# Values of two pairs in one stretch every second round of an attention kernel

## The chip, the cores and the metric

The kernel runs on one core of one Trainium2 chip. The metric is the device time of one execution in microseconds (us); the median of 3 runs before the change is 1143.32 us (1143.23 to 1143.61). The engines are named as in the profile: PE (TensorE matmul), PEld (TensorE weight load), DVE (VectorE), ACT (ScalarE), POOL (GpSimd), SP (SyncE, which issues the DMAs).

## The reference

x has 32 sequences of 256 tokens with 128 features. The block is a pre-norm attention followed by a pre-norm feed-forward part, in fp32:

```python
h = silu(layernorm(x) @ W1.T + b1) @ W2.T + b2      # 128 -> 128 -> 128
q, k, v = split(h @ Wg.T + bg)                      # 16 heads of 64
dots = einsum(q, k) * 64 ** -0.5
dots = where(j >= i + 64, -inf, dots)               # keys up to 63 ahead are seen
x = x + einsum(softmax(dots), v) @ Wo.T + bo
x = x + gelu(layernorm(x) @ w1 + b1) @ w2 + b2      # 128 -> 512 -> 128
```

## The kernel before

The attention runs over 16 groups of two sequences (512 tokens). A group has 8 rounds (`unit`, u = 0 to 7); round u computes the scores of pair u, that is of two heads. The group loop is unrolled for the first and the last group and runs as a hardware loop for the 14 between. After the groups the feed-forward part follows, 16 chunks of 512 tokens.

Every matrix product is split: an operand is kept as a high part and a low part (`q_hi`, `q_lo`), and `split_product` (L214 to L216) issues three matmuls. Each result in PSUM is so evacuated twice: ACT writes the high part, and DVE subtracts to make the low part (L1094).

The order is written out by hand for each engine; the engines meet by semaphores. In round u the PE does: `scores` of pair u for sequence b = 0 and 1 (L636, contraction over 64 rows, the two heads side by side, shape 64*128 in the profile); `values` of pair u-2 (L669, 64 output columns for each head, shape 128*64); the products k and q of pair u+1 (128*128); `transposes` of the probabilities of pair u-1, for b = 0 (6) and b = 1 (7) (L646, L650); one `out_projection` of pair u-3; and then the round's entries of the table `TASKS`: blocks of v for this or the next group ("v"), and the four stages that prepare the next group's h ("tx", "m1", "m2") and close the group before ("ty").

PSUM has 8 banks. Four hold scores and, later, the transposed probabilities; `pv_ps` holds the values, `o_ps` the output projection summed over 8 pairs, and `ring` is two banks that k, q, v and the tasks share. `home` says which of the two an entry takes, `held` who was there last, and `free` makes the PE wait until that one was evacuated: for v by ACT (`v_ready`), for k and q by DVE's low part (`k_ready`, `q_ready`).

The chain of one round on the other engines: DVE takes the row maxima of the scores (L1123), ACT the exponentials (L888), DVE the inverse of the row sums (L1132), POOL multiplies (`normalise`, L410), the PE transposes in the next round, and ACT (L918) and DVE (L1188, L1191) copy the result into `probs_t`, which the values read. ACT writes the values to `o_f32` (`values_out`, L879), POOL splits them into `o_hi` and `o_lo` (`values_parts`, L417, L420). In before, ACT's order in a round is: exponentials b = 0, `values_out`, k_hi, q_hi, copy b = 0, exponentials b = 1 first head, copy b = 1, exponentials b = 1 second head, and the block of v. DVE's is: row maxima b = 0 and b = 1, inverse sums b = 0, a task's work (in round 0 the `moments` of the next group's layer norm, L1099 and L1104), k_lo, q_lo, copies, inverse sums b = 1. The PE's scores of round u+1 wait for q_lo and k_lo of pair u+1 and for the copies out of their banks.

Of the kernel before, what the change touches and what calls it, by code (L numbers as in the profile page):

```python
# [32 lines left out]
F32 = mybir.dt.float32  # L33
# [35 lines left out]

PROBS_OFF = ((0, 2 * KEYS[0]), (KEYS[0], 2 * KEYS[0] + KEYS[1]))  # L70
# [12 lines left out]
def preln_block(nc, x, w1t, w2t, wgt, wot, fw1, fw2, biases, out):  # L83
    ctx = ExitStack()
    with ctx:
# [13 lines left out]
        work = sb("work", [P, 12 * 512])  # L99
# [3 lines left out]
        probs = work[:, 0:8 * 512].rearrange("p (r c) -> p r c", r=4)  # L103
        probs_t = work[:, 8 * 512:12 * 512].rearrange("p (h c) -> p h c", h=2)
# [40 lines left out]
        f_first_parts = [(h_hi[:, :], h_lo[:, :]), (hs_hi[:, :], hs_lo[:, :])] + f_parts[2:]  # L145
# [100 lines left out]
        FIRST_V_PS = (pv_ps, o_ps)  # L246
# [9 lines left out]
        def seq(b):  # L256
# [36 lines left out]
        MOMENTS_AT, NORMAL_AT, SILU_AT, PARTS_AT, SWAP_AT, Y_AT = 0, 1, 4, 5, 7, 3  # L293
# [85 lines left out]
        def _(pool):  # L379
# [33 lines left out]
            def values_parts(pair, p):  # L413
# [3 lines left out]
                pool.tensor_scalar(o_hi[:, p % 2, :], o_f32[:, :], 1.0, 1.0, ALU.mult,  # L417
                                   ALU.mult).then_inc(o_hi_ready, 1)
                pool.wait_ge(o_hi_ready, pair + 1)
                pool.tensor_tensor(o_lo[:, p % 2, :], o_f32[:, :], o_hi[:, p % 2, :].bitcast(F32),  # L420
# [19 lines left out]
            def unit(it, u, first, last):  # L440
# [91 lines left out]
            group(GROUPS - 1, last=True)  # L532
            values_parts(GROUPS * PAIRS - 2, PAIRS - 2)
# [13 lines left out]
        def _(pe):  # L547
            def free(task):

                kind, it, i = task  # L550
                if kind == "v":
                    pe.wait_ge(v_ready, it * 8 + i + 1 - V_FIRST)
                elif kind in "qk":
# [99 lines left out]
            def values(it, p, first):  # L653
# [7 lines left out]
                if not (first and p == 0):  # L661
                    pe.wait_ge(o_f32_ready, pair)
# [73 lines left out]
            def unit(it, u, first, last, held):  # L736
# [11 lines left out]
                if last and u == PAIRS - 1:  # L748
                    f_transpose_x(1)
# [685 lines left out]
```

## Time and profile before

| what | value |
|---|---|
| median of 3 runs | 1143.32 us |
| the profiled execution: device time | 1143.71 us |
| its span, first to last instruction | 1141.8 us |
| PE busy | 1132.6 us (99%) |
| PEld busy | 933.9 us (82%) |
| ACT busy | 1017.0 us (89%) |
| DVE busy | 902.4 us (79%) |
| POOL busy | 858.9 us (75%) |
| granted TensorE clock | 1.000 over the span |

The shares are of the span. The ends of matmuls are modelled, so the PE's busy share says that matmuls were in flight, not that the array was full. The groups' loop fills the stretch from 14.9 to about 1021 us, with a last round after that; the feed-forward part follows up to the end. DMA moves 11.58 MB at 10 GB/s on average and is nearly idle between 90 us and the last tenth of the span.

### The profile page before, as it was taken

How to read it: one execution, taken by the hardware profiler on the slowest of the kernel's cores; microseconds unless marked ns; L12 is line 12 of the kernel's file. 1: busy time of each engine (PE TensorE's matmuls, PEld its weight loads, DVE VectorE, ACT ScalarE, POOL GpSimd, SP SyncE). 2: the span in 40 equal slices, each digit the busy share in tenths (PEclk: the TensorE clock that was granted, in tenths of full speed). 3: DMA queues.
4: the chain of work that ended last, by engine and by line, in shares of the span. 5: the costliest groups of instructions: out<-in, count | busy, mean ns of one | idle time of the engine just before them, and what ended most of it. 6: DMA issues, size and time to landing. Idle time of an engine off the chain costs nothing.

```text
span 1141.8 us, 32975 instructions
## 1 busy us (share of the span) xinstructions
PE 1132.6 (99%) x9553; PEld 933.9 (82%) x9553; DVE 902.4 (79%) x3537; ACT 1017.0 (89%) x3076; POOL 858.9 (75%) x1691
## 2 busy tenths in 40 slices
PE   8999999999999999999999999999999999999998
PEld 7788888888888888888888888888888888877887
DVE  8877787778778778777787777877777787887996
ACT  7988898888989898888989888988899898989997
POOL 5997978778787878788887878788787878784220
PEclk9999999999999999999999999999999999999999
DMA  6200000000000000000000000000000000000111
GB/s 190 57 2 3 2 0 0 0 0 0 0 0 0 0 0 0 0 0 0 0 0 0 0 0 0 0 0 0 0 0 0 0 0 0 1 2 10 38 45 56
DMA packets 13123, 11.58 MB, mean 10 GB/s; under 512 B 673, under 2 KB 10401, under 8 KB 13089
## 3 DMA queue, kind: packets, MB, share of 16 engines
q1 hardware_dynamic: 13088, 11.16, 3.3%
q8 instruction: 17, 0.28, 0.1%
q14 instruction: 18, 0.14, 0.0%
HBM read 6.96 MB, written 4.19 MB: 10 GB/s over the span
## 4 chain that ended last, share of the span: by engine, by line
PE 94%; ACT 3%; DVE 2%; issue 0%; DVEq 0%
PE bank L669 18%; PE bank L636 17%; PE bank L214 15%; PE bank L650 14%; PE bank L215 13%; PE bank L216 13%; ACT work L888 1%; PE bank L646 1%; DVE work L1123 1%; PE bank L677 1%; PE bank L601 1%; PE bank L566 1%; PE bank L701 1%; PE bank L783 0%; ACT k_hi L879 0%
## 5 line engine op out<-in xcount | busy, mean ns | idle before, releaser
L888 ACT ACTIVATE work<-work,row_min 128x192 f32<-128x192 f32 (+1 forms) x1024 | 485.1, 478 | 104.2 <-DVE row_min L1123 103.4
L410 POOL TENSOR_SCALAR work<-work,inv_sum 128x256 f32<-128x256 f32 (+2 forms) x1024 | 439.1, 443 | 134.7 <-DVE inv_sum L1132 132.9
L1123 DVE CUSTOM_DVE_ANT_0 work<-bank,mask 128x192 f32<-128x192 f32 (+1 forms) x512 | 169.5, 387 | 78.1 <-PE bank L636 75.0
L669 PE MATMUL bank<-work,v 128*64 128x256 f32 (+1 forms) x2048 | 222.0, 359 | 0.0
L650 PE MATMUL bank<-ident,work 128*128 128x128 f32 x1536 | 202.5, 272 | 0.0
L888 ACT ACTIVATION_READ_ACCUMULATOR work<-work,row_min 128x1 f32 x1024 | 197.2, 193 | 0.0
L650 PEld LDWEIGHTS bank<-ident,work 128*128 128x128 f32 x1536 | 178.8, 140 | 15.1
L669 PEld LDWEIGHTS bank<-work,v 128*64 128x64 f32 x2048 | 135.7, 136 | 59.8 <-issue 0.7
L420 POOL TENSOR_TENSOR o_lo<-o_f,o_hi 128x512 fp32r<-128x512 f32 x128 | 165.7, 1294 | 10.7
L1123 DVE CUSTOM_DVE_ANT_0 work<-bank,mask_turned 128x192 f32<-128x192 f32 (+1 forms) x512 | 168.6, 386 | 0.0
L636 PE MATMUL bank<-k_hi,q_hi 64*128 64x192 f32 (+1 forms) x1024 | 156.5, 301 | 1.5 <-DVE q_lo L1094 0.7
L636 PE MATMUL bank<-k_lo,q_hi 64*128 64x192 f32 (+1 forms) x1024 | 143.3, 275 | 0.0
L636 PE MATMUL bank<-k_hi,q_lo 64*128 64x192 f32 (+1 forms) x1024 | 143.1, 274 | 0.0
L1094 DVE SCALAR_TENSOR_TENSOR k_lo<-bank,bias,k_hi 128x512 fp32r<-128x512 f32 (+1 forms) x129 | 95.6, 741 | 59.4 <-ACT k_hi L879 59.4
L1188 DVE COPY work<-bank 128x384 f32<-128x384 f32 x256 | 129.5, 547 | 0.6 <-PE bank L650 0.6
L918 ACT COPY work<-bank 128x384 f32<-128x384 f32 x256 | 121.1, 473 | 0.2 <-PE bank L650 0.2
L636 PEld LDWEIGHTS bank<-k_hi,q_hi 64*128 64x128 f32 x1024 | 97.7, 186 | 27.2 <-issue 8.8
L214 PE MATMUL bank<-both_hi,w_hi 128*128 128x512 f32 (+1 forms) x271 | 116.7, 431 | 0.8 <-DVE xnt_lo L1093 0.6
L405 POOL TENSOR_SCALAR work<-work,inv_sum 64x64 f32<-64x64 f32 x256 | 80.7, 315 | 35.9 <-DVE inv_sum L1132 35.1
L215 PE MATMUL bank<-both_lo,w_hi 128*128 128x512 f32 (+1 forms) x271 | 103.5, 382 | 0.0
L216 PE MATMUL bank<-both_hi,w_lo 128*128 128x512 f32 (+1 forms) x271 | 103.4, 381 | 0.0
L1132 DVE RECIPROCAL inv_sum<-row_sum 128x4 f32<-128x4 f32 x256 | 45.3, 177 | 72.9 <-ACT work L888 72.8
(151 smaller groups left out, 2498.2 us busy)
## 6 DMA issues: line engine op xcount, KB each, us to landing
out<-x_all SPq DMA_DIRECT2D x15, 256.0 KB, 2.3
x_all<-in_wgt SPq DMA_DIRECT2D x2, 448.0 KB, 4.9
x_all<-in_wgt SPq DMA_DIRECT2D x2, 256.0 KB, 4.2
late_raw<-in_wot SPq DMA_DIRECT2D x1, 512.0 KB, 6.3
late_raw<-in_fw SPq DMA_DIRECT2D x2, 256.0 KB, 6.8
x_all<-in_x SPq DMA_DIRECT2D x2, 128.0 KB, 2.2
x_all<-in_x SPq DMA_DIRECT2D x1, 256.0 KB, 6.4
out<-x_all SPq DMA_DIRECT2D x2, 128.0 KB, 1.9
```

What stands on the lines that cost most here:

```text
L214: eng.matmul(out_ap, w[0], a[0], start=first, stop=False)
L215: eng.matmul(out_ap, w[0], a[1], start=False, stop=False)
L216: return eng.matmul(out_ap, w[1], a[0], start=False, stop=last)
L410: last = pool.tensor_scalar(a, a, scale, 1.0, ALU.mult, ALU.mult)
L420: pool.tensor_tensor(o_lo[:, p % 2, :], o_f32[:, :], o_hi[:, p % 2, :].bitcast(F32), ALU.subtract).then_inc(o_ready, 1)
L636: last = pe.matmul(dst, q[head, queries], own, start=n == 0, stop=n == 2)
L650: last = pe.transpose(s_ps[b][hd][:, to:to + P], own[:, at:at + P], ident[:, :])
L669: last = pe.matmul(dst, v[:, 2 * b + j, head:head + HEAD_DIM], src, start=j == 0, stop=j == 1)
L888: last = act.activation(a, a, ACT.Exp, bias=row_min[:, s % 4, n:n + 1], scale=-1.0, accum_out=row_sum[:, s % 4, n:n + 1])
L918: act.copy(probs_t[:, 0, slice(*PT_COPIED[b])], s_ps[b][0][:, slice(*T_SPAN[b])]).then_inc(pt_ready[0], 1)
L1123: last = dve.tensor_tensor_reduce(out=probs[:, s % 4, PROBS_OFF[hd][i]:PROBS_OFF[hd][i] + KEYS[i]], in0=s_ps[s % 2][hd][:, M_OFF[i]:M_OFF[ ...
L1188: last = dve.tensor_copy(probs_t[:, 1, slice(*PT_COPIED[b])], s_ps[b][1][:, slice(*T_SPAN[b])])
```

## The change

Values move from every round to the odd rounds: an odd round u computes first the values of pair u-3, into bank `ring[0]`, and then those of pair u-2, into `pv_ps`. An even round has none. `probs_t` gets a second buffer (by the pair's parity) and `o_hi`, `o_lo` four in place of two; `work` grows for that from 12 x 512 to 8 x 896 columns. The output projection stays at one per round and takes the pair four back. In even rounds it stands between the two sets of transposes. The `TASKS` table, the assignment to the two ring banks, and the rounds of silu, its parts and the projection's evacuation are set anew; the moments stand at the end of DVE's round 0 behind the second inverse sums, and the inverse deviations open POOL's round 1.

```diff
-        work = sb("work", [P, 12 * 512])
+        work = sb("work", [P, 8 * T_COLS])
...
-        probs_t = work[:, 8 * 512:12 * 512].rearrange("p (h c) -> p h c", h=2)
+        probs_t = work[:, 4 * T_COLS:].rearrange("p (n h c) -> p n h c", n=2, h=2)
...
-        TASKS = {0: (("v", 0, 2), ("v", 0, 3)), 1: (("v", 0, 4), None), 2: (("v", 0, 5), ("tx", 1, 0)),
-                 3: (("v", 0, 6), ("m1", 1, 0)), 4: (("v", 0, 7), None), 5: (("ty", -1, 0), None),
-                 6: (("m2", 1, 0), None), 7: (("v", 1, 0), ("v", 1, 1))}
+        TASKS = {0: (("v", 0, 1), ("v", 0, 2)), 1: (("v", 0, 3), None), 2: (("v", 0, 4), ("tx", 1, 0)),
+                 3: (("v", 0, 5), None), 4: (("v", 0, 6), ("m1", 1, 0)), 5: (("ty", -1, 0), None),
+                 6: (("v", 0, 7), ("m2", 1, 0)), 7: (("v", 1, 0), None)}
...
-            return 1 if kind in ("q", "tx", "m1", "ty") or (kind == "v" and i in (1, 3)) else 0
+            return 0 if (kind, i) in (("v", 1), ("v", 4), ("v", 6), ("v", 7)) or kind == "kq"[1 - i % 2] else 1
...
-        MOMENTS_AT, NORMAL_AT, SILU_AT, PARTS_AT, SWAP_AT, Y_AT = 0, 1, 4, 5, 7, 3
+        MOMENTS_AT, NORMAL_AT, SILU_AT, PARTS_AT, SWAP_AT, Y_AT = 0, 1, 5, 6, 7, 4
...
@@ POOL, unit @@
+                if u == MOMENTS_AT + 1 and not first:
+                    inverse_deviations(it + 1, mv_ready, rstd_step, rstd_ready)
+                if u % 2 == 0 and not (first and u < 4):
+                    values_parts(n - 3, (u - 3) % PAIRS)
                 normalise(n * 2, 2 * u)
...
-                if u == MOMENTS_AT and not first:
-                    inverse_deviations(it + 1, mv_ready, rstd_step, rstd_ready)
...
-                if not (first and u < 2):
-                    values_parts(n - 2, (u - 2) % PAIRS)
+                if u % 2 and not (first and u == 1):
+                    values_parts(n - 3, (u - 3) % PAIRS)
                 normalise(n * 2 + 1, 2 * u + 1)
...
@@ PE, free and unit @@
+                elif kind == "values":
+                    pe.wait_ge(o_f32_ready, it * PAIRS + i + 1)
...
-                if not (first and u < 2):
-                    values(*pair_before(it, u, 2), first and u == 2)
+                if u % 2 and not (first and u == 1):
+                    group_of, p = pair_before(it, u, 3)
+                    free(held[0])
+                    held[0] = ("values", group_of, p)
+                    values(group_of, p, first, ring[0])
+                    values(*pair_before(it, u, 2), first, pv_ps, 1)
...
-                    for b in range(2):
-                        transposes(before, 2 * p + b, True)
+                    transposes(before, 2 * p, True)
+                    if u % 2 or first and u < 4:
+                        transposes(before, 2 * p + 1, True)
...
-                if not (first and u < 3):
-                    out_projection(*pair_before(it, u, 3), first)
+                if not (first and u < 4):
+                    out_projection(*pair_before(it, u, 4), first)
+                    if u % 2 == 0:
+                        transposes(before, 2 * p + 1, True)
...
@@ ACT, unit @@
                     exponentials(n * 2, 2 * u)
-                if not (first and u < 2):
-                    values_out(n - 2, (u - 2) % PAIRS, first and u == 2)
+                if u % 2 and not (first and u == 1):
+                    values_out(n - 3, (u - 3) % PAIRS, first, ring[0])
+                    exponentials(n * 2 + 1, 2 * u + 1, (0,))
...
-                        probs_t_out(n * 2 - 2 + b, b)
-                    exponentials(n * 2 + 1, 2 * u + 1, (b,))
+                        probs_t_out(n * 2 - 2 + b, b, u - 1)
+                    if b or u % 2 == 0 or first and u == 1:
+                        exponentials(n * 2 + 1, 2 * u + 1, (b,))
+                if u % 2 and not (first and u == 1):
+                    values_out(n - 2, (u - 2) % PAIRS, first)
...
@@ DVE, unit @@
-                for task in reversed(tasks_before(it, u, first, last)):
-                    if task and task[0] != "v":
-                        evacuate(task)
+                even_task = tasks_before(it, u, first, last)[1]
+                if even_task and even_task[0] != "v":
+                    evacuate(even_task)
...
                 reciprocals(n * 2 + 1, 2 * u + 1)
+                if u == MOMENTS_AT and not first:
+                    if last:
+                        dve.wait_ge(x1_ready, 2)
+                    moments(following, it + 1, stats_done, mv_ready)
@@ the tail on the PE, behind the last group @@
+            out_projection(end, PAIRS - 4, False)
             values(end, PAIRS - 2, False)
```

On the PE, at the start of round 2 of a middle group, behind the last scores. Before:

```order
L636 MATMUL bank<-k_hi,q_lo 128x256 x2
L657 REGISTER_ALU
L669 MATMUL bank<-work,v 64x256 x2
L669 MATMUL bank<-work,v 64x192 x2
L669 MATMUL bank<-work,v 64x256 x2
L669 MATMUL bank<-work,v 64x192 x2
L214 MATMUL bank<-both_hi,w_hi 128x512
L215 MATMUL bank<-both_lo,w_hi 128x512
```

and now (lines are those of the changed file, in which L643 is the scores, L676 the values, L216 to L218 the split product):

```order
L643 MATMUL bank<-k_hi,q_lo 128x256 x2
L216 MATMUL bank<-both_hi,w_hi 128x512
L217 MATMUL bank<-both_lo,w_hi 128x512
L218 MATMUL bank<-both_hi,w_lo 128x512
L216 MATMUL bank<-both_hi,w_hi 128x512
L217 MATMUL bank<-both_lo,w_hi 128x512
```

The 16 matmuls of the values are gone from the even round; k and q follow the scores directly.

On the PE, in the later part of the same round, up to the first product of a block of v (`bank<-w_hi,both_hi`). Before:

```order
L650 MATMUL bank<-ident,work 128x128 x6
L641 REGISTER_ALU
L643 ISA
L646 MATMUL bank<-ident,work 128x128
L650 MATMUL bank<-ident,work 128x128 x6
L214 MATMUL bank<-o_hi,w_hi 128x512
L215 MATMUL bank<-o_lo,w_hi 128x512
L216 MATMUL bank<-o_hi,w_lo 128x512
L554 REGISTER_ALU
L214 MATMUL bank<-w_hi,both_hi 128x4x64
```

and now:

```order
L657 MATMUL bank<-ident,work 128x128 x6
L216 MATMUL bank<-o_hi,w_hi 128x512
L217 MATMUL bank<-o_lo,w_hi 128x512
L218 MATMUL bank<-o_hi,w_lo 128x512
L648 REGISTER_ALU
L650 ISA
L653 MATMUL bank<-ident,work 128x128
L657 MATMUL bank<-ident,work 128x128 x6
L561 REGISTER_ALU
L216 MATMUL bank<-w_hi,both_hi 128x4x64
```

The output projection moved in front of the second transposes; the same instructions stand ahead of the block of v.

On DVE, at the end of round 0 and the start of round 1. Before, the moments (BN_STATS, BN_AGGR) stand ahead of k_lo in the middle of round 0:

```order
L1099 BN_STATS stats<-x_all 128x6
L1101 REGISTER_ALU
L1104 BN_AGGR mean_var<-stats 128x2 x4
L1141 REGISTER_ALU
L1094 SCALAR_TENSOR_TENSOR k_lo<-bank,bias,k_hi 128x512
L1094 SCALAR_TENSOR_TENSOR q_lo<-bank,bias_q,q_hi 128x512
```

and now behind the second inverse sums (RECIPROCAL), directly ahead of the row maxima of round 1:

```order
L1211 TENSOR_TENSOR work<-bank,own_half 128x2x128
L1152 RECIPROCAL inv_sum<-row_sum 128x4
L1119 ISA
L1119 BN_STATS stats<-x_all 128x6
...
L1124 BN_AGGR mean_var<-stats 128x2 x4
L1138 ISA
L1139 REGISTER_ALU
L1143 ISA work,row_min<-bank,mask 128x192
```

## Rows read from the trace of the kernel before

**Rows 1.** The page: busy time by engine, and the chain that ended last by engine.
```profile
PE 1132.6 (99%) x9553; PEld 933.9 (82%) x9553; DVE 902.4 (79%) x3537; ACT 1017.0 (89%) x3076; POOL 858.9 (75%) x1691
...
PE 94%; ACT 3%; DVE 2%; issue 0%; DVEq 0%
```

**Rows 2.** Stretches, rounds 0 to 2: length, busy PE, PEld, DVE, ACT, POOL; clock.
```profile
458.21:466.57 8.36, 8.36 (x75) 7.04 (x74) 6.70 (x32) 7.31 (x24) 5.95 (x15) 1.00 0.00 0
466.57:474.24 7.67, 7.67 (x69) 6.34 (x68) 6.42 (x27) 6.60 (x22) 6.61 (x13) 1.00 0.00 0
474.24:482.33 8.09, 8.09 (x73) 6.74 (x72) 5.84 (x24) 7.24 (x25) 6.23 (x13) 1.00 0.00 0
```

**Rows 3.** Timeline of the PE, round 6: start us, us, instruction.
```profile
505.72 0.36 PE L636 MATMUL bank<-k_hi,q_hi 64*128 64x192 f32 x2
...
507.09 0.28 PE L636 MATMUL bank<-k_hi,q_lo 64*128 64x256 f32 x2
507.30 1.74 PE L669 MATMUL bank<-work,v 128*64 128x256 f32 x16
...
509.30 0.40 PE L215 MATMUL bank<-both_lo,w_hi 128*128 128x512 f32 x1
...
509.77 0.39 PE L214 MATMUL bank<-both_hi,w_hi 128*128 128x512 f32 x1
```

**Rows 4.** Timeline, two narrow windows: values' second and sixth couple of 256-column matmuls.
```profile
507.57 0.39 PE L669 MATMUL bank<-work,v 128*64 128x256 f32 x2
...
508.32 0.39 PE L669 MATMUL bank<-work,v 128*64 128x256 f32 x2
```

**Rows 5.** Timeline of the PE, round 0 of the first group, which has no values.
```profile
16.31 0.28 PE L636 MATMUL bank<-k_hi,q_lo 64*128 64x256 f32 x2
...
16.86 0.40 PE L215 MATMUL bank<-both_lo,w_hi 128*128 128x512 f32 x1
```

**Rows 6.** Timeline of all engines, round 0 of the middle group of rows 2.
```profile
459.36 0.36 DVE L1123 CUSTOM_DVE_ANT_0 work<-bank,mask 128x192 f32<-128x192 f32 x1 [1.05 <-PE bank L636]
...
460.11 0.46 ACT L888 ACTIVATE work<-work,row_min 128x192 f32<-128x192 f32 x1 [1.05 <-DVE row_min L1123]
...
461.98 0.67 ACT L879 ACTIVATE o_f<-bank,bias 128x512 f32<-128x512 f32 x1
...
462.11 0.18 DVE L1132 RECIPROCAL inv_sum<-row_sum 128x4 f32<-128x4 f32 x1 [0.17 <-ACT work L888]
462.24 0.87 DVE L1099 BATCH_NORM_STATS2 stats<-x_all 128x6 f32 x4
...
462.55 0.67 ACT L879 ACTIVATE k_hi<-bank,bias 128x512 fp32r<-128x512 f32 x1
...
463.26 0.38 DVE L1104 BATCH_NORM_AGGREGATE mean_var<-stats 128x2 f32<-128x6 f32 x4
...
465.20 0.28 PE L215 MATMUL bank<-w_lo,both_hi 128*128 128x256 f32 x1
...
466.35 0.58 ACT L904 COPY v<-bank 128x512 f32<-128x512 f32 x1
```

**Rows 7.** Timeline of DVE and ACT in rounds 5 and 6: delays from instruction to instruction.
```profile
502.68 0.67 ACT L879 ACTIVATE k_hi<-bank,bias 128x512 fp32r<-128x512 f32 x1
...
503.38 0.75 DVE L1094 SCALAR_TENSOR_TENSOR k_lo<-bank,bias,k_hi 128x512 fp32r<-128x512 f32 x1 [0.97 <-ACT k_hi L879]
...
506.97 0.36 DVE L1123 CUSTOM_DVE_ANT_0 work<-bank,mask 128x192 f32<-128x192 f32 x1 [0.18 <-issue]
```

**Rows 8.** Timeline, round 2 of the first group: a block of v waits for k_lo.
```profile
34.25 0.75 DVE L1094 SCALAR_TENSOR_TENSOR k_lo<-bank,bias,k_hi 128x512 fp32r<-128x512 f32 x1 [0.97 <-ACT k_hi L879]
...
35.06 0.38 PE L214 MATMUL bank<-w_hi,both_hi 128*128 128x256 f32 x1 [0.72 <-DVE k_lo L1094]
35.28 0.28 PE L215 MATMUL bank<-w_lo,both_hi 128*128 128x256 f32 x1
```

**Rows 9.** Timeline of the PE, last group: the start of round 7.
```profile
1021.14 0.36 PE L636 MATMUL bank<-k_hi,q_hi 64*128 64x192 f32 x2 [0.58 <-DVE work L1188]
```

More of the change, by code:

```diff
@@ L144, in preln_block @@
         f_parts = [(o_hi[:, k, :], o_lo[:, k, :]) for k in range(HCHUNKS)]
-        f_first_parts = [(h_hi[:, :], h_lo[:, :]), (hs_hi[:, :], hs_lo[:, :])] + f_parts[2:]
+        f_first_parts = [(h_hi[:, :], h_lo[:, :]), (hs_hi[:, :], hs_lo[:, :]),
+                         (q_hi[:, :], q_lo[:, :]), (k_hi[:, :], k_lo[:, :])]
         bank = [ctx.enter_context(nc.psum_tensor(f"bank{i}", [P, 512], F32)) for i in range(8)]
@@ L416, in values_parts @@
                 pool.sem_inc(pool_passed, 1)
[L417 removed]
+                pool.tensor_scalar(o_hi[:, p % HCHUNKS, :], o_f32[:, :], 1.0, 1.0, ALU.mult,
                                    ALU.mult).then_inc(o_hi_ready, 1)
                 pool.wait_ge(o_hi_ready, pair + 1)
[L420 removed]
+                pool.tensor_tensor(o_lo[:, p % HCHUNKS, :], o_f32[:, :], o_hi[:, p % HCHUNKS, :].bitcast(F32),
                                    ALU.subtract).then_inc(o_ready, 1)
@@ L608, in out_projection @@
                 last = split_product(pe, o_ps[:, :], w_parts(W_O + p * P),
-                                     (o_hi[:, p % 2, :], o_lo[:, p % 2, :]), first=p == 0, last=p == PAIRS - 1)
+                                     (o_hi[:, p % HCHUNKS, :], o_lo[:, p % HCHUNKS, :]), first=p == 0, last=p == PAIRS - 1)
                 if p == PAIRS - 1:
@@ L651, in transposes, with values @@
                     last.then_inc(t_done, 1)
-            def values(it, p, first):
+            def values(it, p, first, ps=pv_ps, passed=0):
                 pair = it * PAIRS + p
@@ L660, in values @@
                     pe.wait_ge(v_first, V_FIRST)
-                if not (first and p == 0):
-                    pe.wait_ge(o_f32_ready, pair)
+                if ps is pv_ps and not (first and p == 1):
+                    pe.wait_ge(o_f32_ready, pair - passed)
                 for b in range(2):
@@ L745, in unit @@
                     scores(it, u, b, first)
-                if not (first and u < 2):
-                    values(*pair_before(it, u, 2), first and u == 2)
+                if u % 2 and not (first and u == 1):
[4 more added lines that the diff above has]
+                    values(*pair_before(it, u, 2), first, pv_ps, 1)
                 if last and u == PAIRS - 1:
+                    free(held[0])
                     f_transpose_x(1)
@@ L775, in group @@
             def group(it, first=False, last=False):
-                held = [("k", it, 0), ("q", it, 0)] if first else [("v", it, 0), ("v", it, 1)]
+                held = [("k", it, 0), ("q", it, 0)] if first else [("q", it, 0), ("v", it, 0)]
                 for u in range(PAIRS):
@@ L914, in evacuate, with probs_t_out, values_out @@
                     identity(h_hi[:, :], ps[:, :], B_2).then_inc(h_hi_ready, 1)
-            def probs_t_out(g, b):
+            def probs_t_out(g, b, p):
                 act.wait_ge(t_done, g * 2 + 1)
-                act.copy(probs_t[:, 0, slice(*PT_COPIED[b])], s_ps[b][0][:, slice(*T_SPAN[b])]).then_inc(pt_ready[0], 1)
-            def values_out(pair, p, first):
+                act.copy(probs_t[:, p % 2, 0, slice(*PT_COPIED[b])], s_ps[b][0][:, slice(*T_SPAN[b])]).then_inc(pt_ready[0], 1)
+            def values_out(pair, p, first, ps=pv_ps):
                 act.wait_ge(pv_done, pair + 1)
@@ L1232, in unit @@
                 n = it * PAIRS + u
+                odd_task = None if u % 2 else tasks_before(it, u, first, last)[0]
+                if odd_task and odd_task[0] != "v":
+                    evacuate(odd_task)
                 row_maxima(n * 2, 2 * u, first)
@@ L1249, in unit @@
                 following = 0 if last else it + 1
-                if first and u == 0:
-                    values_first(1)
-                if u == MOMENTS_AT:
-                    if first:
-                        dve.wait_ge(x_1_in, 16)
-                    if last:
-                        dve.wait_ge(x1_ready, 2)
+                if u == MOMENTS_AT and first:
+                    dve.wait_ge(x_1_in, 16)
                     moments(following, it + 1, stats_done, mv_ready)
```

32 lines of the change are left out of this document (17 added, 15 removed).

## The prediction

> **What bounds the kernel now.** I read the page first: the PE has matmuls in flight for 99% of the span, and the chain of waits that ended last runs through the PE for 94% of it, through ACT for 3% and DVE for 2% [rows 1]. ACT is busy for 89%. So the PE sets the pace, but ACT is close behind, and the question is where a shorter PE meets ACT and DVE. Second, the busy times by round of a middle group: a round is as long as the PE's own work, 8.36, 7.67 and 8.09 us for rounds 0 to 2, with the PE busy for all of it, and the granted clock is at its upper level throughout [rows 2]. These windows are cut at each round's first scores. Third, the timeline of one round. Below, "at 1.90" means us after the first scores matmul of the round.
>
> **What the PE saves.** Values have the shape 128\*64, scores 64\*128, products and transposes 128\*128, and at each change of shape the next matmul comes late. From the last scores to the second matmul of k it is 509.30 - 507.09 = 2.21 us with one pair's values between [rows 3] and 16.86 - 16.31 = 0.55 without any [rows 5]; the second k matmul is taken, since the first two behind a change are both late. So one stretch costs 1.66. Within a stretch half of the values takes 508.32 - 507.57 = 0.75 [rows 4], so a second pair's values in the same stretch add 1.50. Two rounds now cost 2 x 2.21 = 4.42 there; changed, 0.55 + 2.21 + 1.50 = 4.26. That saves 0.16 for every stretch that goes. There are 128 pairs, of which 126 have their values in the rounds and 2 in the tail; 126 stretches become 63. The gain is 63 x 0.16 = 10.1 us. The 0.55 is one reading, taken where k's operands had long been there; its ends are a change from scores to k that costs nothing (0.2 more saved for each) and one that costs as much as both changes of shape that it replaces (nothing saved). I keep 0.16, which is what the rows give.
>
> These rows show the change of shape as lost time. The Trainium skill says it as a rule (TensorEngine Tiling (Array Packing), Key Properties): a change of tiling mode drains the array, a change of tile alone does not. The trace agrees in the size above, and by that rule alone the sum would end here, at 10.1 us less; that is the first rival.
>
> The number of matmuls, transposes and evacuations stays the same; the output projection still comes once per round. Moving it between the two transposes changes only which follows which among 128\*128 forms, and I cost that at nothing: between these the rows of k, q and transposes run on at their own pace. The second buffers of `probs_t` and `o_hi`/`o_lo` take SBUF, not time.
>
> **What becomes late: the even rounds.** An even round loses 1.66 us of PE work, but the chain on DVE and ACT in front of k_lo loses only `values_out`. Worked from [rows 6]: exponentials start at 460.11 - 458.21 = 1.90, the four take until 461.98, that is 1.87. In the even round k_hi stands where o_f stood: 3.77. k_lo starts 0.70 after k_hi (502.68 to 503.38) and takes 0.75 [rows 7]: ready at 5.22. The block of v at the end of the even round goes to the ring bank in which k was made (`home`: v1, v4, v6, v7 in bank 0, where odd k are), so `free` makes it wait for k_lo. A PE that waits so starts 0.06 after k_lo's end (35.00 to 35.06) and has its second matmul 0.22 later [rows 8]: 5.28 and 5.50. Without the wait that second matmul would come at 465.20 - 458.21 - 1.66 = 5.33 [rows 6]. So the PE stands for 0.17 us in every even round. Before, the same block came 1.66 later and k_lo only 0.57 (461.98 to 462.55), so the wait was covered. That it can bite is in the trace: in round 2 of the first group, which has no output projection, a block of v waited 0.72 for k_lo [rows 8]. Behind this wait on the PE stand the block's own 6 matmuls and the round's second task, then the next scores. Bounds: nothing (below nothing is excluded, a wait gives no time back) and 0.35, if k_hi's start slips by as much again.
>
> **Round 1.** The moments no longer stand before k_lo in round 0; they follow the inverse sums of b = 1. These come late in round 0: v's copy starts at 466.35 - 458.21 - 0.57 = 7.57, the inverse sums 0.13 behind that start (461.98 to 462.11), the moments another 0.13 later (462.24) and last 463.64 - 462.24 = 1.40 [rows 6]: they end at 9.23. Row maxima start 0.18 behind DVE's work before [rows 7]: 9.41. Round 0 is now 8.36 - 1.66 + 0.17 = 6.87 long, so round 1's row maxima start at 2.54 of that round in place of 459.36 - 458.21 = 1.15. Exponentials 0.75 later (3.29), `values_out` behind four of them (5.16), its end 0.67 later (5.83), seen by the PE at 5.89. For that waits q of pair 2: its bank, `ring[0]`, holds the values of pair u-3. Without a wait q starts at 509.77 - 505.72 + 1.50 = 5.55 [rows 3]. The PE waits 0.34. Queued behind it: both sets of transposes, the projection, a block of v. Bounds: nothing, if the moments overlap the scores of round 1 better, and 0.6.
>
> **Round 3.** Its first values go to `ring[0]`, where round 2's block of v was. That block's copy ends at 7.57 + 0.58 = 8.15, seen at 8.21; the values could start at 8.09 - 1.66 + 0.17 + 1.58 = 8.18 [rows 2, 3]. A wait of 0.03. If the even rounds did not wait, it would be 0.20 here, and round 1's would be 0.51: the three terms share one budget, so the sum is steadier than its parts.
>
> In the odd rounds I find no wait: the PE's work there is 1.50 longer, and k_hi, the copies and the second exponentials fit before the next scores. POOL has the same work as before, and what it makes is transposed only in the next round; I cost it at nothing, hidden under the PE's products, and if that cover is gone its lateness shows as waits of the transposes.
>
> Sum for a group: 4 x 0.17 + 0.34 + 0.03 = 1.05 us, for the 15 groups behind the first 15.8 us.
>
> **The ends.** In the first group round 2's wait for k_lo grows by 1.66 - 0.57 = 1.1, since the values no longer fill the time; round 0 has one block of v less to fill with. I take 1.5 (bounds 0 and 3). In the last group rounds 4 and 6 lose their m1 and m2, and DVE still does layer-norm work before k_lo there: k_lo then starts at 462.11 + 1.53 = 463.64, that is at 5.43 in place of 4.47, 0.96 later, in two rounds. Before, the copies behind that work held the scores of round 7 for 0.58 [rows 9]. So 1.9 - 0.6, with the copies about 1.5 (bounds 0 and 3).
>
> **Sum.** The profiled execution took 1143.71 us, 1.9 around its span of 1141.8. -10.1 + 15.8 + 1.5 + 1.5 = +8.7: 1152.4 us. The median of the runs before is 0.4 below the profiled execution, so I forecast 1152 us for the median, 0.8% slower. Its own range: with no wait in even rounds, 0.51 + 0.20 = 0.71 in a group and nothing at the ends, -10.1 + 10.7 gives 1144; with 0.35 in each even round, about 1.5 in a group, and both ends at 3, -10.1 + 23 + 6 gives 1162.
>
> **Rivals.**
>
> First, the gain comes whole, because ACT and DVE are earlier than I worked out: 1143.3 - 10.1 = 1133. For it speaks that all rounds of the trace are PE-bound with no idle time, so the chains' own earliest times are hidden. Against it, the exponentials in these rounds start right behind DVE and run without a gap into k_hi, so k_lo's time is ACT's and DVE's work end to end. Chance 0.14.
>
> Second, no change, 1143: ACT sets the pace of a couple of rounds, and what the PE saves turns into waits of equal size, 0.7 in a group. ACT's work per round, 7.31, 6.60 and 7.24 [rows 2], is moved, not cut. The Trainium skill (Perfetto Trace Analysis, Identifying the Most-Contended Engine) judges the PE by its weight loads rather than its matmuls and tells to work on the engine with the highest occupancy. By it ACT, at 89% against 82%, comes before the PE, and a saving on the PE alone would be worth nothing. The trace bears it out in part: rounds are as long as the PE's work. Chance 0.10.
>
> Third, slower than forecast: ACT is late into the odd rounds as well. In round 0 its second copy of v ends by 7.57 + 2 x 0.58 = 8.73, and round 1's exponentials may start at 6.87 + 1.90 = 8.77. This decides once ACT is 0.04 later than worked out, where no moments hold DVE back (rounds 2, 4 and 6); then each even-odd couple loses some 0.25 more, 4 x 15 x 0.25 = 15: 1167. Chance 0.07.
>
> Fourth, the change does not do what it says: scores to k costs as much as the two changes of shape that went, no gain, with the waits as worked out: 1162. Chance 0.05.
>
> **How the numbers follow.** The forecast has 0.64. Faster, by over 0.2% (2.3 us, about what a measurement of this kernel tells from no change), is the first rival: 0.14. Within 0.2% is the second: 0.10. Slower is the rest: 0.76. The range 1139 to 1163 holds the forecast's own range and the second rival, with part of the first (a gain half eaten by waits) and of the fourth.
>
> **What would show it.** Right: the profile after has values in stretches of 32 matmuls; even rounds show an idle PE of 0.1 to 0.3 before the first matmul of a block of v, released by DVE's k_lo; round 1 shows one before q, released by ACT's o_f; a middle group, from its first scores to the next group's, is about 0.4 us longer than before (1.05 - 4 x 0.16). Two rounds without their waits should be 0.16 shorter. Wrong: no such idle time, and groups 0.6 us shorter than before; or idle time of the PE before scores or transposes, released by POOL or by the copies, which I cost at nothing.

## The result: slower, by twice what was forecast

| | us |
|---|---|
| before, median of 4 runs beside it | 1143.46 (1143.23 to 1143.67) |
| changed kernel, median of 4 runs | 1160.76 (1160.69 to 1160.88) |
| ratio | 1.0152 [1.0140, 1.0164] |
| span of the profiled execution | 1158.9 (before 1141.8) |

The forecast was 1152: the sign was right, and of the measured +17.3 us the sum had 8.7. In the page of the changed kernel (busy time by engine; then the chain that ended last) TensorE has lost a point of its share, and the chain leaves it often:

```profile
PE 1140.1 (98%) x9553; PEld 942.7 (81%) x9553; DVE 902.8 (78%) x3536; ACT 1031.5 (89%) x3077; POOL 857.2 (74%) x1691
...
PE 75%; ACT 9%; DVE 4%; issue 4%; POOL 1%; DVEq 0%; ACTq 0%; POOLq 0%
```

Against [rows 1] the instructions of TensorE are the same 9553, but its part of the chain fell from 94% to 75%: ACT (9%) and DVE (4%) now decide more often when it goes on.

Where the time came from is seen when the trace is cut at the first scores of each group:

| stretch | before | after | difference |
|---|---|---|---|
| first group | 61.94 | 63.45 | +1.5 |
| second group | 63.56 | 64.99 | +1.4 |
| each of the 13 middle groups | 63.56 | 64.23 | +0.67, together +8.7 |
| last group and all behind it | 175.2 | 180.5 | +5.3 |

With 0.1 ahead of the first group that is, unrounded, 17.1, the difference of the spans. If 15 groups are counted at +0.67, 10.0 us lie in the steady rounds and 7.0 at the two ends. The forecast had 15 x (1.05 - 4 x 0.16) = 6.1 and 8.7 - 6.1 = 2.6. So both parts were too small, by about 4 us each.

One middle group's first four rounds (length, busy PE, PEld, DVE, ACT, POOL; clock), cut as in [rows 2]:

```profile
464.62:471.51 6.89, 6.89 (x60) 5.95 (x59) 5.27 (x24) 5.94 (x19) 5.81 (x12) 1.00 0.00 0
471.51:481.05 9.54, 9.43 (x85) 7.41 (x85) 7.88 (x35) 8.00 (x28) 7.12 (x14) 1.00 0.00 0
481.05:487.67 6.62, 6.62 (x57) 5.66 (x56) 5.42 (x24) 5.85 (x19) 5.78 (x12) 1.00 0.00 0
487.67:496.99 9.32, 9.25 (x85) 7.86 (x85) 6.66 (x27) 8.81 (x29) 5.87 (x13) 1.00 0.00 0
```

A whole middle group, before and then changed:

```profile
458.21:521.77 63.56, 63.56 (x562) 52.48 (x561) 49.80 (x202) 56.95 (x182) 51.28 (x103) 1.00 0.00 0
464.62:528.85 64.23, 64.05 (x562) 53.08 (x561) 49.83 (x203) 57.81 (x182) 51.19 (x102) 1.00 0.00 0
```

Short even rounds and long odd ones, as forecast (6.87 and 6.60 for rounds 0 and 2). Small waits hide in the modelled ends of matmuls: rounds 0 and 2 look busy throughout. The weight loads show them. Two waits of the whole group (in total, times, longest), then the load ahead of round 0's block of v and that ahead of round 1's q (idle time and releaser in brackets):

```profile
PEld bank L216 <- DVE k_lo L1114: 0.6, 4, 0.2
PEld bank L216 <- ACT o_f L895: 0.5, 1, 0.5
```
```profile
469.90 0.19 PEld L216 LDWEIGHTS bank<-w_hi,both_hi 128*128 128x128 f32 x1 [0.18 <-DVE k_lo L1114]
...
477.33 0.19 PEld L216 LDWEIGHTS bank<-both_hi,w_hi 128*128 128x128 f32 x1 [0.54 <-ACT o_f L895]
```

Both are waits that the forecast named, with the releasers that it named: four times per group for k_lo, once for the output copy. The third one, ahead of round 3's first values, is measured by the experiments below.

### The profile page after: what moved, and what is told of

Its sections match the earlier page's. It is cut to its first block, busy times and chain, and to the rows that moved or that the text cites. A ratio compares the mean times of both kernels' runs of the same rounds, so it can differ in the third digit from the quotient of the medians.

```text
span 1158.9 us, 32948 instructions
## 1 busy us (share of the span) xinstructions
PE 1140.1 (98%) x9553; PEld 942.7 (81%) x9553; DVE 902.8 (78%) x3536; ACT 1031.5 (89%) x3077; POOL 857.2 (74%) x1691
## 4 chain that ended last, share of the span: by engine, by line
PE 75%; ACT 9%; DVE 4%; issue 4%; POOL 1%; DVEq 0%; ACTq 0%; POOLq 0%
PE bank L216 13%; PE bank L643 13%; PE bank L676 13%; PE bank L657 12%; PE bank L217 11%; PE bank L218 11%; ACT work L904 7%; DVE work L1143 1%; PE bank L653 1%; DVE stats L1119 1%; ACT q_hi L914 1%; ACT o_f L895 1%; PE bank L608 1%; POOL work L412 1%; PE bank L684 1%
## 5 line engine op out<-in xcount | busy, mean ns | idle before, releaser
L676 PE MATMUL bank<-work,v 128*64 128x256 f32 (+1 forms) x2048 | 208.1, 356 | 0.9
L657 PE MATMUL bank<-ident,work 128*128 128x128 f32 x1536 | 205.8, 272 | 0.3 <-DVE row_min L1143 0.3
L676 PEld LDWEIGHTS bank<-work,v 128*64 128x64 f32 x2048 | 146.5, 137 | 50.2 <-issue 4.2
L643 PE MATMUL bank<-k_hi,q_hi 64*128 64x192 f32 (+1 forms) x1024 | 156.3, 301 | 3.2 <-DVE work L1208 1.9
L643 PE MATMUL bank<-k_lo,q_hi 64*128 64x192 f32 (+1 forms) x1024 | 143.2, 275 | 0.0
L643 PE MATMUL bank<-k_hi,q_lo 64*128 64x192 f32 (+1 forms) x1024 | 143.1, 274 | 0.0
L216 PE MATMUL bank<-both_hi,w_hi 128*128 128x512 f32 (+1 forms) x271 | 118.6, 438 | 2.6 <-issue 0.7
L643 PEld LDWEIGHTS bank<-k_hi,q_hi 64*128 64x128 f32 x1024 | 97.7, 186 | 28.8 <-ACT work L934 10.2
L218 PE MATMUL bank<-both_hi,w_lo 128*128 128x512 f32 (+1 forms) x271 | 103.5, 382 | 0.0
L895 ACT ACTIVATE k_hi<-bank,bias 128x512 fp32r<-128x512 f32 (+1 forms) x129 | 87.0, 674 | 17.7 <-PE bank L218 17.6
```

What stands on the lines that cost most here:

```text
L216: eng.matmul(out_ap, w[0], a[0], start=first, stop=False)
L218: return eng.matmul(out_ap, w[1], a[0], start=False, stop=last)
L643: last = pe.matmul(dst, q[head, queries], own, start=n == 0, stop=n == 2)
L657: last = pe.transpose(s_ps[b][hd][:, to:to + P], own[:, at:at + P], ident[:, :])
L676: last = pe.matmul(dst, v[:, 2 * b + j, head:head + HEAD_DIM], src, start=j == 0, stop=j == 1)
```

## Experiments

The theory after the result: the saving is there, TensorE gives it back in waits, and these were sized too small in the steady rounds and above all at the ends. The rival: ACT's sum of work sets the rounds, so that a wait taken away only comes back elsewhere. All kernels start from the changed one; beside them ran the kernel before, at 1143.0 to 1143.4 us. The intervals reach some 2 us to either side, so a gain of under 2 us is read from the lengths of rounds in the traces, not from the total. The edits are shown abridged, with comments added behind `#`.

| run | median us | against before |
|---|---|---|
| v in another bank | 1156.86 | 1.0122 [1.0106, 1.0139] |
| moments in round 7 | 1154.68 | 1.0099 [1.0082, 1.0116] |
| k, q early in even rounds | 1155.09 | 1.0106 [1.0089, 1.0123] |
| values split by k | 1176.20 | 1.0288 [1.0271, 1.0305] |
| activation later, first group | 1160.00 | 1.0152 [1.0135, 1.0169] |
| POOL's gap, first group | 1160.11 | 1.0147 [1.0132, 1.0163] |
| last group, rows moved | 1159.12 | 1.0140 [1.0123, 1.0157] |
| last group, odd rounds | 1158.43 | 1.0131 [1.0115, 1.0146] |
| four edits | 1149.31 | 1.0050 [1.0033, 1.0067] |
| and k, q early | 1138.95 | 0.9962 [0.9948, 0.9976] |
| and the last group, odd rounds | 1136.96 | 0.9946 [0.9933, 0.9960] |

### The even rounds: the bank, or what stands behind it

```
 def home(kind, i):
-    return 0 if (kind, i) in (("v", 1), ("v", 4), ("v", 6), ("v", 7)) or kind == "kq"[1 - i % 2] else 1
+    if kind == "v" and i in (1, 4, 6, 7):
+        return 2          # ring[2] = pv_ps
+    return 0 if kind == "kq"[1 - i % 2] else 1
```

> Blocks 1, 4, 6 and 7 of v go into the bank of the second values stretch, which is free in even rounds, instead of the bank that k has just filled. Theory A (the shared bank is what costs the even rounds): the wait of about 0.19 us before the block of v goes in each of the four even rounds of a group, and the 0.13 us before the first values of round 3 goes too; round 1's wait for the output copy grows by what round 0 gives, since the vector engine's moments don't move. So rounds 0, 2, 4 and 6 fall by 0.15 to 0.2 us (6.89, 6.62, 6.89, 6.90 to about 6.70, 6.45, 6.70, 6.70), round 3 from 9.32 to about 9.19, round 1 rises from 9.54 to at most 9.73: 0.5 to 0.9 us a group, 8 to 13 us over the whole, 1148 to 1153 us. Theory B (ScalarE sets the pace, the banks only show where TensorE meets it): the waits move to the next round and the time stays within 2 us of 1160.8.

The total fell by 3.9 us, which lies between the ranges of the two theories; the even rounds fell by 0.02 to 0.06 us only. Round 3 did fall to 9.18, which shows its wait for the block of v, and round 1 rose to 9.59; a group is 0.26 us shorter. Round 0 of this kernel, vector engine and TensorE:

```profile
466.05 0.75 DVE L1123 SCALAR_TENSOR_TENSOR k_lo<-bank,bias,k_hi 128x512 fp32r<-128x512 f32 x1 [0.39 <-ACT k_hi L904]
466.72 0.74 DVE L1123 SCALAR_TENSOR_TENSOR q_lo<-bank,bias_q,q_hi 128x512 fp32r<-128x512 f32 x1
...
466.68 0.37 PE L216 MATMUL bank<-w_hi,both_hi 128*128 128x256 f32 x1
...
467.51 0.39 PE L216 MATMUL bank<-w_hi,both_hi 128*128 128x256 f32 x1
467.74 0.28 PE L217 MATMUL bank<-w_lo,both_hi 128*128 128x256 f32 x1
```

The block of v starts at 466.68, ahead of k_lo's end (466.80): the bank is no longer in its way. But the second task needs the bank of q, and q_lo ends at 467.46; it starts 0.05 behind that, and its second matmul comes 0.23 later, where within a block it is 0.12. That second wait stood right behind the first and costs nearly as much. Theory A falls for the even rounds; the bank was where the wait showed, not all that caused it. What makes k_lo and q_lo late? In round 0 of the changed kernel, ACT and then DVE:

```profile
466.52 0.46 ACT L904 ACTIVATE work<-work,row_min 128x192 f32<-128x192 f32 x1 [0.95 <-DVE row_min L1143]
...
468.40 0.67 ACT L895 ACTIVATE k_hi<-bank,bias 128x512 fp32r<-128x512 f32 x1
468.97 0.67 ACT L914 ACTIVATE q_hi<-bank,bias_q 128x512 fp32r<-128x512 f32 x1
...
469.10 0.75 DVE L1114 SCALAR_TENSOR_TENSOR k_lo<-bank,bias,k_hi 128x512 fp32r<-128x512 f32 x1 [0.40 <-ACT k_hi L895]
```

ACT had been idle until 466.52; then four exponentials stand ahead of k_hi. That is an order, not a sum of work:

```
-    exponentials(n * 2, 2 * u)                      # ACT, even rounds
+    exponentials(n * 2, 2 * u, (0,))
+    evacuate(("k", *pair_after(it, u)))
+    evacuate(("q", *pair_after(it, u)))
+    exponentials(n * 2, 2 * u, (1,))               # k, q no longer behind all four
-    reciprocals(n * 2, 2 * u)                       # DVE, ahead of k_lo
+    reciprocals(n * 2, 2 * u)                       # DVE: now behind k_lo and q_lo
```

> In even rounds ScalarE evacuates k and q between the exponentials of the first and of the second head instead of behind all four, and the vector engine forms the first inverse sums behind the low parts of k and q. Theory C, formed from the run that moved the blocks of v to another bank (even rounds fell by 0.05 us only, since the second task then waits for the low part of q, 0.74 us behind that of k): the even rounds are set by ScalarE's order, four exponentials ahead of the evacuation of k; the low parts come about 1 us earlier and TensorE no longer waits there: rounds 0, 2, 4 and 6 fall from 6.89, 6.62, 6.89 and 6.90 by 0.15 to 0.2 us each, round 1 rises by what round 0 gives (the moments don't move): 0.5 to 0.7 us a group, 7 to 11 us, 1150 to 1154 us. Theory B (ScalarE's sum of work sets the even rounds, in whatever order): the second head's exponentials, inverse sums and POOL's products come 1.2 us later and the scores or the transposes wait for them instead: even rounds stay within 0.05 us, 1158 to 1162 us.

Length and busy time of rounds 0 to 3, then two of the group's waits (in total, times, longest):

```profile
461.06:467.74 6.68, 6.68 (x60) 5.93 (x59) 5.48 (x24) 5.86 (x19) 5.34 (x11) 1.00 0.00 0
467.74:477.49 9.75, 9.51 (x86) 7.49 (x85) 7.61 (x34) 8.21 (x29) 7.62 (x16) 1.00 0.00 0
477.49:483.91 6.42, 6.42 (x58) 5.63 (x57) 5.79 (x25) 5.64 (x18) 5.09 (x11) 1.00 0.00 0
483.91:493.41 9.50, 9.23 (x85) 7.86 (x84) 6.22 (x26) 8.99 (x29) 6.59 (x14) 1.00 0.00 0
```
```profile
PEld bank L676 <- ACT v L920: 0.3, 1, 0.3
PE bank L676 <- ACT v L920: 0.3, 1, 0.3
```

The even rounds came down by 0.20 each, so theory C holds for them. Round 1 rose by 0.21, as expected, since the moments had not moved. More came back than expected in round 3, which rose by 0.20, and in rounds 5 and 7, by 0.07 each: their first values now meet a block of v whose copy ends as before. A group gained 0.26 (mean of 13 groups) instead of 0.5 to 0.7. The waits share one budget, and one edit alone largely moves them. The total, 1155.1, lies between the two theories' ranges and is no verdict; the rounds are.

### Round 1: the moments

```
-    if u == MOMENTS_AT and not first:      # end of round 0
-        moments(following, it + 1, stats_done, mv_ready)
+    if u == PAIRS - 1 and not last:        # round 7, between inverse sums and k_lo
+        moments(it + 2, it + 2, stats_done, mv_ready)   # for group 14: moments(0, ...)
```

> The moments of a group stand in round 7 of the group before, between the inverse sums and the low part of k, where the vector engine is idle for 2.0 us, instead of at the end of round 0; the same work in another place. Theory A (the moments push the row maxima of round 1, and with them the output copy that releases q): round 1 falls from 9.54 to about 9.17 us, the other rounds stay; 14 or 15 groups by 0.3 to 0.4 us make 4 to 6 us, 1155 to 1157 us. Theory B (round 1 is late because of what ScalarE does there, whatever the vector engine does): round 1 stays above 9.4 us and the time within 1 us of 1160.8.

Round 1 and its neighbours:

```profile
461.73:468.62 6.89, 6.89 (x61) 5.96 (x60) 5.27 (x24) 5.92 (x19) 5.81 (x12) 1.00 0.00 0
468.62:477.79 9.17, 9.17 (x87) 7.50 (x86) 7.43 (x28) 8.53 (x28) 7.04 (x14) 1.00 0.00 0
```

9.17, as theory A had it, and nothing came back in another round: a group of 63.86 against 64.23 (means of 13). The total fell by 6.1 us, 0.3 more than the range had. Of what the moments cost where the change put them, 0.37 us of a group, the forecast had 0.34.

### The ends

```
-F_MOMENTS_AT, F_NORMAL_AT = (3, 6), 4
+F_MOMENTS_AT, F_NORMAL_AT = (3, 7), 5       # "rows moved";  (1, 5), 3 in "odd rounds"
 values(end, PAIRS - 2, False)
-out_projection(end, PAIRS - 3, False)
 ...  transposes(end, SLOTS - 2 + b, False)
+out_projection(end, PAIRS - 3, False)
```

> Only the last group and what follows it: the moments and the normalised rows that it prepares for the feed-forward part move from even rounds (4 and 6) to odd rounds (5 and 7), and the output projection three pairs back is issued behind the last transposes instead of ahead of them. Theory A (the forecast's term for the ends was too small because these instructions stand ahead of the low part of k in rounds where a block of v waits for it): round 4 of the last group falls from 7.95 to about 6.9 us, round 6 from 7.25 to about 6.9, and the wait of 1.56 us for the low part of the output behind the last round shrinks by 0.5 to 1.5: 2 to 3 us in all, 1158 to 1159 us. Theory B (the ends wait for POOL or for the transfers' data, not for the place of these instructions): the waits move behind and the time stays within 0.5 us of 1160.8.

> Only the last group: its extra moments and normalised rows go to odd rounds (moments in 1 and 5, rows in 3), so that none stands in round 7, where the run before left them and where POOL's reciprocal root stood ahead of the split of the outputs; and the output projection three pairs back is issued behind the last transposes. Theory A (ends): rounds 4 and 6 of the last group as with that run or shorter (7.24 and 6.49, against 7.95 and 7.25 now), and the waits for the low part of the outputs behind the last round come to 0.3 to 0.8 us instead of 1.56: 2.5 to 3.5 us in all, 1157.3 to 1158.3 us. Theory B (the waits behind the last round are POOL's sum of work and only change place): 1159 us, as with that run.

In the changed kernel these are the waits at the end of rounds 4 and 6 of the last group, and behind round 7 (TensorE):

```profile
1017.00 0.39 PE L216 MATMUL bank<-w_hi,both_hi 128*128 128x256 f32 x1 [1.38 <-DVE k_lo L1114]
...
1033.27 0.38 PE L216 MATMUL bank<-w_hi,both_hi 128*128 128x256 f32 x1 [0.67 <-DVE k_lo L1114]
...
1047.37 0.50 PE L216 MATMUL bank<-o_hi,w_hi 128*128 128x512 f32 x1 [1.49 <-POOL o_lo L422]
```

The first run gave 1.6 us: rounds 4 and 6 fell from 7.95 and 7.25 to 7.24 and 6.48, but moments in round 7 put POOL's reciprocal root ahead of the split of an output, and the time from round 7's first scores to the end stayed at 124.6 us (124.4). The second gave 2.3: rounds 4 and 6 are 6.49 and 6.50, rounds 1 and 2 pay 0.46 and 0.94 for it, the wait of 1.49 is gone, and from round 7 on it is 123.6. So the place of these instructions and POOL's split are real costs of the change, though less was recovered than expected.

In the first group one wait was new and long. Round 5, DVE, POOL and the scores behind it:

```profile
56.99 3.41 DVE L1203 SCALAR_TENSOR_TENSOR z<-e,z 128x512 f32<-128x512 f32 x1
60.32 0.74 DVE L1114 SCALAR_TENSOR_TENSOR k_lo<-bank,bias,k_hi 128x512 fp32r<-128x512 f32 x1
...
56.26 1.28 POOL L501 TENSOR_TENSOR w_lo<-late_raw,w_hi 128x512 fp32r<-128x512 f32 x1
57.52 1.74 POOL L412 TENSOR_SCALAR work<-work,inv_sum 128x192 f32<-128x192 f32 x4
59.24 0.62 POOL L419 TENSOR_SCALAR o_hi<-o_f 128x512 fp32r<-128x512 f32 x1
59.94 1.61 POOL L422 TENSOR_TENSOR o_lo<-o_f,o_hi 128x512 fp32r<-128x512 f32 x1
...
62.33 0.36 PE L643 MATMUL bank<-k_hi,q_hi 64*128 64x192 f32 x2 [1.19 <-DVE work L1208]
```

The product of the activation takes 0.66 us in every other group. Two runs, one for each engine:

```
-    if u == SILU_AT and not last: silu(it + 1)               # DVE, ahead of k_lo
+    if u == SILU_AT and not (last or first): silu(it + 1)    # the other groups: as it was
...
+    if u == SILU_AT and first: silu(1)                       # behind copies and inverse sums
```

> Only the first group: the product of the activation (two operands in SBUF, 3.41 us in round 5 of the first group, 0.66 us in every other group) is issued behind the copies of the transposed values and the second inverse sums of that round instead of ahead of the low part of k. Theory A (the 3.41 us are what makes the scores of round 6 wait 1.27 us): that wait goes, round 5 of the first group falls from 9.73 to 8.5 to 8.9 us, 1159 to 1160.2 us. Theory B (the copies are late for another reason): no change, 1160.8 us within 0.4.

```
-    if first and u in (4, 6):       # POOL: low part of the late weights
+    if first and u in (5, 6):
```

> Only the first group: POOL's 1.28 us subtraction for the low part of a late weight moves from the end of round 4 to the end of round 5; the vector engine's order stays, the activation product still stands ahead of the low part of k in round 5. Theory A (the product's two operands in SBUF are held out for as long as POOL works without a pause, 3.41 us against 0.66 elsewhere; POOL's back-to-back row is what it waits for): POOL is now idle when the product starts, it takes 0.66 to 1.2 us, and round 5 of the first group falls from 9.73 to 8.5 to 8.9 us; 1159 to 1160 us. Theory B (the product is slow for a reason of its own, as its place in the program or its data): it stays above 3 us and round 5 above 9.5 us, 1160.8 us.

With POOL's subtraction moved away, the vector engine's order being the same:

```profile
56.99 0.66 DVE L1203 SCALAR_TENSOR_TENSOR z<-e,z 128x512 f32<-128x512 f32 x1
...
57.27 1.13 POOL L412 TENSOR_SCALAR work<-work,inv_sum 128x192 f32<-128x192 f32 x2 [0.97 <-DVE inv_sum L1152]
```

3.41 became 0.66 at the same place, and round 5 fell from 9.73 to 8.54, in the other run to 8.54 too. So POOL's work without a pause held the product. The total moved less. The subtraction now delays rounds 6 and 8 (7.43 instead of 6.94, and the second group's round 0 is 8.16 instead of 7.38), which takes back what round 5 gave: 1160.1 is not clear of 1160.8. With the product moved instead, the first two groups together are 1.0 us shorter; two runs are at 1159.2, and two at 1160.9, whose mean granted clock is 0.999.

### Is the saving there?

```
     values(group_of, p, first, ring[0])
-    values(*pair_before(it, u, 2), first, pv_ps, 1)
     run(("k", *pair_after(it, u)))
+    values(*pair_before(it, u, 2), first, pv_ps, 1)    # odd rounds but the last group's round 7
     run(("q", *pair_after(it, u)))
```

> In odd rounds the two pairs of values are no longer one stretch: k's product stands between them (in all but the last round). Only the saving from one stretch less is at stake. By the forecast's own price (a stretch costs 1.66 us more than the shape around it, a second pair inside it 1.50) every odd round grows by 0.16 us: round 5 from 8.89 to 9.05, round 7 from 9.19 to 9.35; in round 1 the wait for the output copy (0.37 us) disappears because 1.5 us more work now lies ahead of q, so 9.54 goes to about 9.33. Sum over a group 3 x 0.16 - 0.2 = +0.25 to +0.3, 1164 to 1166 us. By the rival without a saving from the change of shape round 5 stays at 8.89 and the time falls by the 15 waits of round 1, 5.5 us, to 1155 us.

Round 1's wait disappeared as expected (9.53 in all), but rounds 3, 5 and 7 grew by 0.34, 0.35 and 0.36: twice the price, and the total by 15.4 us. Round 5: k's first and last matmul, the second pair's values, q's first two:

```profile
513.90 0.50 PE L216 MATMUL bank<-both_hi,w_hi 128*128 128x512 f32 x1
...
514.47 0.39 PE L218 MATMUL bank<-both_hi,w_lo 128*128 128x512 f32 x1
514.79 1.73 PE L676 MATMUL bank<-work,v 128*64 128x256 f32 x16
516.46 0.50 PE L216 MATMUL bank<-both_hi,w_hi 128*128 128x512 f32 x1
516.79 0.40 PE L217 MATMUL bank<-both_lo,w_hi 128*128 128x512 f32 x1
```

The expectation had counted the stretch as one change. Between scores and k a values stretch replaces one change of shape by two, so it costs one more; between two products it adds two. 0.35 is two changes of 0.17 to 0.18, and the forecast's 0.16 for a stretch that goes is one. The rival without a saving (1155 us) falls.

### All together

> The blocks of v in the other bank, the moments in round 7, the first group's activation product behind the copies, and the last group's moments and normalised rows in odd rounds, together. If the parts add: moments -5.3, v bank -5 (with round 1 no longer bound), first group -1.1, last group -1.6 us: 1147 to 1149 us, still behind the kernel before. Rival (the waits overlap, and one that is removed uncovers the next): 1150 to 1154 us.

> The same four edits and the early evacuation of k and q in even rounds. Theory C: with it no round of the middle groups waits any more; the rounds are 6.70, 9.17, 6.45, 9.18, 6.70, 8.89, 6.70, 9.19 us, 62.98 us a group against 64.23 now and 63.56 in the kernel before; 15 x 1.25 = 18.8 and 2.7 at the ends: 1138 to 1141 us, faster than the kernel before (1143.0). Theory B (ScalarE's sum sets the even rounds): no better than without the early evacuation, 1147 to 1150 us.

> The five edits that gave 1138.95 us, with the last group's extra moments and normalised rows in rounds 1, 3 and 5 and the output projection three pairs back behind the last transposes. Theory A: the middle groups stay at 62.89 us; round 5 of the last group falls from 9.34 to about 8.9 us, and the waits of 0.8 and 1.7 us for the low parts of the outputs behind the last round shrink by 1 to 2 us together: 1136 to 1138 us. Theory B (POOL's sum of work behind the last round sets it): 1138.5 to 1139 us.

The four edits gave 1149.3, 0.3 past what adding them said. With k and q early as well TensorE is busy throughout a middle group, and no weight load in it waits for a low part, an output copy or a block of v any more; rounds 0 to 3 and the whole group:

```profile
454.32:461.00 6.68, 6.68 (x61) 5.93 (x60) 5.47 (x24) 5.91 (x19) 5.35 (x11) 1.00 0.00 0
461.00:470.15 9.15, 9.15 (x86) 7.49 (x86) 6.95 (x27) 8.74 (x29) 7.54 (x16) 1.00 0.00 0
470.15:476.58 6.43, 6.43 (x58) 5.63 (x57) 5.68 (x24) 5.42 (x18) 5.10 (x11) 1.00 0.00 0
476.58:485.73 9.15, 9.15 (x85) 7.49 (x84) 6.20 (x26) 8.94 (x29) 6.59 (x14) 1.00 0.00 0
...
454.32:517.21 62.89, 62.89 (x562) 52.63 (x561) 49.94 (x203) 58.18 (x182) 51.19 (x102) 1.00 0.00 0
```

62.89 against 63.56 before: 0.67 for four stretches less, 0.17 each. ACT is busy for 58.18 of it, 92.5%, and does not hold TensorE. The Trainium skill (Perfetto Trace Analysis, Identifying the Most-Contended Engine) would work on the engine with the highest occupancy, judging TensorE by its weight loads (52.63), and so come to ACT. In this group ACT's order counted and its occupancy did not; the measurement decides. With the last group's edits the kernel takes 1136.96 us, 0.5% under the kernel before. The page of that kernel, busy time and chain:

```profile
PE 1123.0 (99%) x9553; PEld 935.6 (82%) x9553; DVE 902.2 (79%) x3536; ACT 1034.7 (91%) x3077; POOL 854.0 (75%) x1691
...
PE 89%; ACT 2%; POOL 2%; DVE 1%; issue 1%; ACTq 0%; POOLq 0%; DVEq 0%
```

## Why the prediction was half right

**The saving: right.** 10.1 us were forecast from 0.16 per stretch [rows 3 to 5]; the groups without waits show 0.17.

**Even rounds: right in time and in what released them, half right in cause, a little small.** The chain from the exponentials to k_lo was worked out to end 5.22 us into round 0 [rows 6, 7]; it ends at 5.23 (469.85 - 464.62), and the block of v starts at 5.29 for 5.28. The wait was put at 0.17 and is 0.20 by the difference to the rounds without it (6.89 to 6.68). The reason given, the bank shared with k, was only the first of two waits: with another bank q_lo held TensorE in the same place. 4 x 0.03 x 15 is about 2 us of the miss.

**Round 1: right.** 0.34 forecast, 0.37 to 0.39 measured, and moving the moments took it away.

**Round 3: too small.** 0.03 forecast from two times 0.03 us apart; 0.14 to 0.15 measured (means of 13 groups: 9.31 to 9.17 or 9.16). A wait worked out as the difference of two sums of six terms has no second decimal. Together the waits of a group are 64.23 - 62.89 = 1.34 instead of 1.05: the term of 15.8 should have been 20.1.

**The ends: the step that failed most.** "I take 1.5" stood for each end, 3.0 in all, with a bound of 3 for each. With the steady 0.67 taken off for each of the 15 groups behind the first, the first two groups cost 2.3 and the last group with what follows 4.7. But nine matmuls, 1.4 us of work, have moved from the first group to the last and behind it (three of an output projection, 0.23 us apart, and six of a block of v, 0.12 apart). So the waits are about 3.7 and 3.3, the first net of that group's own saving of 0.5: both are over their bound.

In the last group the price of 1.9 for rounds 4 and 6 was too small: they are 7.95 and 7.25 long, and 6.00 each in the last kernel above, where no wait is left in them. That is 3.2, or 2.8 beyond the steady 0.2 of an even round. Missing was the stretch behind the last round, which the forecast left out: two pairs' outputs come out of round 7 together, POOL splits the second one only behind the last pair's products, and an output projection waits 1.49 us; without that wait the stretch was 0.9 shorter. In the first group the forecast looked at rounds 0 and 2 alone; the longest wait came in round 5, 1.19 us, from a product that met a busy POOL. The other waits of that group's first four rounds (for low parts, copies of v and products, up to about 1 us each) were not tried one by one. In the last kernel 3.2 of the 7 us at the ends are gone; what the rest is made of stays open.

**The second buffers, the projection between the transposes and POOL at nothing:** right in the steady rounds, where no wait names POOL; wrong at both ends.

**The rivals.** The whole gain (1133) fell with the waits, yet is nearly what the edits reach: 1136.96, with part of the ends unpaid. No change through ACT's pace is excluded by the groups of 62.89 us, and no saving by these and by the values split by k. ACT late into odd rounds by 15 us did not happen: rounds 5 and 7, 8.89 and 9.19, are within 0.02 of the rounds without waits.

## What to carry over

When work leaves TensorE's path in one round and joins another, work out for the short round when each operand's evacuation ends, for every task in it and not just the first to wait: here the low part of q became the next wait as soon as that of k was out of the way. The place of an evacuation among the exponentials (and of DVE's inverse sums behind it) was worth 10 us (1149.3 to 1138.95) with the same work on every engine. Work out the first and last rounds by their own rows too; here they were 7 of 17 us.

## What was not expected of the hardware

A vector instruction with both operands in SBUF took 3.41 us instead of 0.66 beside a POOL that worked without a pause: it did not get in between POOL's instructions from 57.52 to 59.86, and it ended 0.54 behind the start of the first gap, of 0.08 us (spans on POOL are rough), while POOL's next subtraction took 1.61 instead of 1.29. The Trainium skill (SBUF — State Buffer, Who interferes with whom) says that such an instruction contends with one of POOL that reads SBUF, and calls the lock on the ports that they share exclusive. The trace agrees in kind; here the wait lasted for a whole row of POOL's instructions, six of them.

In two profiles a wait of TensorE cost more than its length. In the profiled execution of the run with the moments in round 7, the clock (seventh figure) at the end of the last group's round 4:

```profile
1010.00:1011.00 1.00, 0.00 (x0) 0.00 (x0) 1.00 (x3) 1.00 (x5) 1.00 (x3) 1.00 0.00 0
...
1012.00:1013.00 1.00, 0.75 (x9) 0.70 (x9) 1.00 (x4) 1.00 (x5) 0.00 (x0) 0.76 0.00 0
1013.00:1014.00 1.00, 1.00 (x13) 1.00 (x12) 0.06 (x1) 0.20 (x1) 0.71 (x3) 0.50 0.00 0
1014.00:1015.00 1.00, 1.00 (x10) 0.82 (x8) 0.99 (x7) 0.24 (x1) 1.00 (x3) 0.50 0.05 16
...
1016.00:1017.00 1.00, 1.00 (x14) 0.78 (x12) 0.80 (x6) 0.73 (x4) 0.00 (x0) 1.00 0.00 0
```

TensorE had stood idle for 1.39 us; then the granted clock went to its lower level, 1.2 GHz, for some 3 us, and round 5 took 10.46 instead of 9.01 us. The profile of the run with v in another bank shows the same behind 1.91 us of idle time (round 5: 10.45), so the profiled executions of both runs hold it. In the profile of the changed kernel an idle time of 1.38 us at the same place was not followed by a fall. Runs whose mean clock is 0.999 are about 1.6 us longer in one of the experiments above; that the fall is the cause there was not seen in a trace.
